# Patch loads on two queues, a column-halved patch embedding ahead of the weight products, and a query selector built by Pool

### What is the reference?

```python
patches = x.reshape(8, 3, 8, 16, 8, 16).transpose(0, 2, 4, 1, 3, 5).reshape(8, 64, 768)
embedded = patches @ Wp + bp                       # (8, 64, 64)
pos = relu(xy @ W1 + b1) @ W2 + b2
h = concatenate([embedded + pos, txt], axis=1)     # (8, 192, 64)
h = h + attn0(layernorm(h))      # products of small weights first (W_alpha with W_beta, ...)
h = h + ffn0(layernorm(h))       # attention with heads, then a mixture of 8 experts, top 2
h = h + attn1(layernorm(h))      # softmax(sum_u Wa[u] * tanh(q[i, u] + k[j, u] + bh[u])) @ z
h = h + ffn1(layernorm(h))       # a second mixture
```

### Which lines change?

The patches' six pieces go out alternately on the queues of SyncE and ScalarE, ahead of w64, the text rows (now on SyncE's queue) and c128. The identity leaves c128 and becomes a tile of its own, eyes, with two stacked 64x64 identities beside it. The embedding's even pieces add up in PSUM partitions 0 to 63 and its odd ones in 64 to 127; a product with the stacked identities adds the halves and transposes. It stands ahead of the weight products. The fills are reordered with hid first, and the waits are for the fills that are read. VectorE scales w64 after the first norm, and Pool spreads rep over LQ in eight copies, after its last work for the router.

```diff
-            for k in range(KC):
-                sp.dma_start(xP[:, k, :], patches[:, k, :]).then_inc(S["ld_x0" if k < KC // 2 else "ld_x1"], 16)
+            for k in range(0, KC, 2):
+                sp.dma_start(xP[:, k, :], patches[:, k, :]).then_inc(S["ld_x0"], 16)
+            sp.dma_start(eyes[:, :], eye_d).then_inc(S["ld_eye"], 16)
+            sp.dma_start(H[NPATCH:P, 0:NT:2, :], txt[:, 0:P - NPATCH, :].rearrange("b p d -> p b d")
+                         ).then_inc(S["ld_txt"], 16)
+            sp.dma_start(H[:, 1:NT:2, :], txt[:, P - NPATCH:TXT, :].rearrange("b p d -> p b d")
+                         ).then_inc(S["ld_txt"], 16)
             sp.dma_start(c128[:, :], c128_d).then_inc(S["ld_c"], 16)
...
-            fills = [(w64[D:128, :], 0.0), (GC[D:128, :], 0.0), (PB[D:128, :, :], 0.0), (TB[D:128, :], 0.0),
-                     (ms[D:128, :], 0.0), (TA[D:128, :], 0.0),
-                     (TA[D:D + 1, :], 1.0), (TB[D:D + 1, :], 1.0), (ms[D:D + 1, :], 1.0), (hid[D:D + 2, :], 1.0),
-                     (ones[:, :], 1.0), (mhalf[:, :], -0.5), (Vall[:, :, :, :], 0.0)]
+            fills = [(hid[D:D + 2, :], 1.0), (mhalf[:, :], -0.5), (GC[D:128, :], 0.0),
+                     (TA[D:128, :], 0.0), (TA[D:D + 1, :], 1.0), (PB[D:128, :, :], 0.0), (TB[D:128, :], 0.0),
+                     (TB[D:D + 1, :], 1.0), (ms[D:128, :], 0.0), (ms[D:D + 1, :], 1.0), (ones[:, :], 1.0),
+                     (w64[D:128, :], 0.0), (Vall[:, :, :, :], 0.0)]
...
+            pool.wait_ge(S["ld_b"], 64)
+            for b in range(B):
+                nc.gpsimd.tensor_copy(LQ[0:3 * U, b, :, :], rep[:, :].unsqueeze(1).to_broadcast([3 * U, NCH, 128])
+                                      ).then_inc(S["rep_ready"], 1)
...
+            for k in range(1, KC, 2):
+                act.dma_start(xP[:, k, :], patches[:, k, :]).then_inc(S["ld_x1"], 16)
             act.dma_start(w64[0:D, :], w64_d).then_inc(S["ld_w64"], 16)
...
+            act.wait_ge(S["emb_mm"], 1)
+            nc.scalar.copy(embS[:, :], bank(4, 128, B * NPATCH)).then_inc(S["emb"], 1)
             act.wait_ge(S["gmm"], 1)
-            act.wait_ge(S["filled"], FILLS)
+            act.wait_ge(S["filled"], 4)
...
+            norm(H, Z, "z1", "z1")
             dve.wait_ge(S["ld_w64"], 16)
             q0, v1 = W64["q"][0], W64["v"][0] + W64["v"][1]
             r0, w31 = W64["rw"][0], W64["w3"][0] + W64["w3"][1]
             V_.tensor_scalar(w64[0:D, q0:v1], w64[0:D, q0:v1], w("ln1")[0:D], None, ALU.mult)
             V_.tensor_scalar(w64[0:D, r0:w31], w64[0:D, r0:w31], w("ln2")[0:D], None, ALU.mult).then_inc(S["lnw_ready"], 1)
-
-            dve.wait_ge(S["ld_b"], 64)
-            V_.tensor_copy(LQ[0:3 * U, :, :, :].rearrange("p b c q -> p (b c) q"),
-                           rep[:, :].unsqueeze(1).to_broadcast([3 * U, B * NCH, 128])).then_inc(S["rep_ready"], 1)
...
+            pe.wait_ge(S["ld_x0"], 16 * (KC // 2))
+            pe.wait_ge(S["ld_x1"], 16 * (KC // 2))
+            pe.wait_ge(S["hid"], 1)
+            pe.wait_ge(S["filled"], 1)
+            for k in range(KC):
+                low = D * (k % 2)
+                mm(ps[low:low + D, 4, 0:B * NPATCH], wpT[:, k, :], xP[:, k, :], start=(k < 2), stop=(k == KC - 1),
+                   skip_group_check=True)
+            mm(ps[0:D, 4, 0:B * NPATCH].rearrange("p (b n) -> p b n", b=B), t66[:, :],
+               hid[:, :].unsqueeze(1).to_broadcast([D + 2, B, NPATCH]), start=False, stop=True,
+               skip_group_check=True).then_inc(S["emb_mm"], 1)
+
+            pe.wait_ge(S["emb"], 1)
+            pe.wait_ge(S["ld_eye"], 16)
+            for b in range(B):
+                last = mm(bank(5, NPATCH, B, D)[:, b, :], embS[:, b * NPATCH:(b + 1) * NPATCH], eyes[:, 128:NEYE])
+            last.then_inc(S["embT"], 1)
+
             pe.wait_ge(S["ld_w64"], 16)
             mm(bank(1, D, D), w("Wa")[0:D], w("Wb")[0:D])
...
-            pe.wait_ge(S["rep_ready"], 1)
+            pe.wait_ge(S["rep_ready"], B)
```

More of the change, by code:

```diff
@@ L64 @@
 _at = 0
-for _name, _n in (("ident", 128), ("qtab", N), ("cos", N), ("sin", N), ("head", NH), ("rank", NE), ("wo", D),
+for _name, _n in (("qtab", N), ("cos", N), ("sin", N), ("head", NH), ("rank", NE), ("wo", D),
                   ("w2", MT * D), ("was", RND * U), ("ba", 1), ("bh", 1), ("b1", NE), ("gamma", D), ("beta", D),
@@ L70, with early_fusion @@
 NC128 = _at
-def early_fusion(nc, patches, wpatch, txt, w64_d, wrrow, tok66, tok3, c128_d, b2_d, idb_d, sel_d, rep_d, mask_d, hot_d, out):
+NEYE = 128 + D
+def early_fusion(nc, patches, wpatch, txt, w64_d, wrrow, tok66, tok3, eye_d, c128_d, b2_d, idb_d, sel_d, rep_d, mask_d, hot_d, out):
     qrows = nc.dram_tensor("qrows", (2, B, 3, P, U), BF16, kind="Internal").ap()
@@ L80, in early_fusion @@
         S = {n: ctx.enter_context(nc.semaphore(n)) for n in (
-            "ld_x0", "ld_x1", "ld_txt", "ld_w64", "ld_dup", "ld_row", "ld_c", "ld_tok", "ld_b", "ld_b2", "ld_hot", "st_q", "ld_q0", "ld_q", "st_out",
+            "ld_x0", "ld_x1", "ld_txt", "ld_eye", "ld_w64", "ld_dup", "ld_row", "ld_c", "ld_tok", "ld_b", "ld_b2", "ld_hot", "st_q", "ld_q0", "ld_q", "st_out",
             "filled", "gc_ready", "gt_ready", "lnw_ready", "rep_ready", "dup_scaled", "w_lead", "w_rest", "w_mid", "w_parts",
@@ L108, in early_fusion @@
         c128 = sb("c128", [128, NC128])
+        eyes = sb("eyes", [128, NEYE])
         xP = sb("xP", [128, KC, B * NPATCH])
@@ L127, in c @@
             return c128[:, at:at + n]
-        ident = c("ident")
+        ident = eyes[:, 0:128]
         H = sb("H", [P, NT, D])
@@ L147, in early_fusion @@
         TB = sb("TB", [128, TOK])
-        embS = sb("embS", [D, B * NPATCH])
+        embS = sb("embS", [128, B * NPATCH])
         ZV = sb("ZV", [D, B * D])
@@ L374, in _ @@
             nc.scalar.copy(GT[:, :], bank(3, D, D)).then_inc(S["gc_ready"], 1)
-            act.wait_ge(S["emb_mm"], 1)
-            nc.scalar.copy(embS[:, :], bank(4, D, B * NPATCH)).then_inc(S["emb"], 1)
             def feature_major(dst, done, ready):
@@ L583, in norm @@
                 scaled(dst, name, ready[-1]).then_inc(S[done], 1)
+            dve.wait_ge(S["embT"], 1)
+            V_.tensor_copy(H[0:NPATCH, 0:NT:2, :], bank(5, NPATCH, B, D)).then_inc(S["h0"], 1)
+            dve.wait_ge(S["h0"], 1)
+            dve.wait_ge(S["ld_txt"], 32)
+            norm(H, Z, "z1", "z1")
             dve.wait_ge(S["ld_w64"], 16)
@@ L1044, in _ @@
             mm(bank(3, D, D), w("Wb")[0:D], w("Wa")[0:D]).then_inc(S["gmm"], 1)
[L1046 to L1056, removed]
             pe.wait_ge(S["ld_c"], 16)
[L1058 to L1061, removed]
             def transposes(src, ready, done, each=True):
@@ L1412, in _ @@
             mixed_to_tokens(3)
-_ARGS = ("patches", "wpatch", "txt", "w64", "wrrow", "tok66", "tok3", "c128", "b2", "idb", "sel", "rep", "mask", "hot")
+_ARGS = ("patches", "wpatch", "txt", "w64", "wrrow", "tok66", "tok3", "eye", "c128", "b2", "idb", "sel", "rep", "mask", "hot")
 def _layout(x, txt, L0_tok_Wp, L0_tok_bp, L0_tok_W1, L0_tok_b1, L0_tok_W2, L0_tok_b2, L0_attn_W_alpha,
@@ L1475, in _layout @@
             was[q, :, r, IB * r + q] = a(L1_attn_Wa)[:, 0]
-    cc = {"ident": np.eye(128, dtype=f), "qtab": np.where(first, cos, sin), "cos": cos, "sin": sin,
+    d["eye"] = np.concatenate([np.eye(128, dtype=f), np.tile(np.eye(D, dtype=f), (2, 1))], 1)
+    cc = {"qtab": np.where(first, cos, sin), "cos": cos, "sin": sin,
           "head": np.arange(128)[:, None] // 32 == np.arange(NH)[None],
```

### What did one profiled run look like?

The page is one execution under the profiler, slowest core; times in us unless marked ns, Lnnn a source line. Parts: engine busy times, 40 slices in busy tenths (PEclk is TensorE's granted clock), DMA queues, the critical chain, the costliest instruction groups (busy, mean ns, idle before and its releaser), DMA issues.

```text
span 467.5 us, 6809 instructions
## 1 busy us (share of the span) xinstructions
PE 345.0 (74%) x2591; PEld 206.4 (44%) x2591; DVE 237.6 (51%) x653; ACT 185.0 (40%) x379; POOL 95.6 (20%) x94
## 2 busy tenths in 40 slices
PE   0638529567574856989999996768989898865992
PEld 0217416356464644643444443524545454532561
DVE  0754642252636376864456694741242424368636
ACT  1012613023334143240222222149777878654640
POOL 8953187750202022000000021000010101010013
PEclk9957557875968585595999998659899989975997
DMA  8630000000000000000000000210000000000001
GB/s 216 180 82 1 1 0 0 1 1 1 0 0 0 0 2 0 1 0 1 0 2 0 0 0 1 26 27 1 0 3 1 1 0 2 1 1 1 0 1 34
DMA packets 9374, 6.93 MB, mean 15 GB/s; under 512 B 8114, under 2 KB 8245, under 8 KB 9091
## 3 DMA queue, kind: packets, MB, share of 16 engines
q1 hardware_dynamic: 7488, 4.74, 4.1%
q10 hardware_dynamic: 1379, 1.65, 1.6%
q0 software_dynamic: 480, 0.18, 0.3%
HBM read 6.06 MB, written 0.69 MB: 14 GB/s over the span
## 4 chain that ended last, share of the span: by engine, by line
PE 50%; DVE 22%; POOL 10%; ACT 10%; issue 5%; DMA 1%; POOLq 0%; SPq 0%; DVEq 0%; ACTq 0%
PE ps L232 45%; ACT SP_ L482 3%; PE ps L1128 3%; DVE SP_ L656 3%; ACT SP_ L412 2%; POOL rstd L301 2%; ACT SP_ L410 2%; POOL hid L290 2%; DVE stat L554 2%; DVE up_sb L641 1%; DVE nmx L649 1%; DVE mv L557 1%; DMA qrows<-qp 1%; DVE SP_ L655 1%; DVE Z L569 1%
## 5 line engine op out<-in xcount | busy, mean ns | idle before, releaser
L232 PE MATMUL ps<-xP,W 128*128 (+3 forms) x360 | 75.8, 360 | 5.9 <-ACT LQ_ L503 4.0
L482 ACT ACTIVATE SP_<-ps 128x1152 f32<-128x1152 f32 x64 | 68.4, 1129 | 23.6 <-PE ps L232 23.0
L298 POOL TENSOR_SCALAR rstd<-mv 96x4 f32<-96x4 f32 x20 | 7.6, 378 | 283.8 <-DVE mv L557 241.7
L232 PEld LDWEIGHTS ps<-xP,W 128*128 128x128 bf16 (+1 forms) x360 | 35.1, 107 | 37.8 <-issue 16.8
L232 PE MATMUL ps<-RH,LQ_ 102*128 102x384 bf16 x192 | 43.7, 357 | 10.0 <-DMA LQ_<-qrows 6.1
L436 ACT ACTIVATE up_sb<-ps 128x384 f32<-128x384 f32 (+1 forms) x44 | 21.5, 490 | 65.2 <-PE ps L232 64.6
L232 PE MATMUL ps<-SP_,c 128*32 128x192 f32 x768 | 41.2, 351 | 4.3 <-DVE headq L863 4.3
L232 PE MATMUL ps<-TB,headq 128*96 (+2 forms) x128 | 31.0, 387 | 7.3 <-POOL headq L328 5.7
L232 PEld LDWEIGHTS ps<-SP_,c 128*32 128x32 f32 x768 | 23.3, 115 | 19.2 <-issue 8.4
L232 PEld LDWEIGHTS ps<-RH,LQ_ 102*128 102x128 bf16 x192 | 16.0, 104 | 34.8 <-issue 15.1
L802 DVE TENSOR_TENSOR up_sb<-up_sb,ps 128x384 f32<-128x384 f32 (+1 forms) x33 | 18.2, 550 | 20.6 <-ACT up_sb L436 20.6
(11 more groups left out here) (256 smaller groups left out, 584.3 us busy)
## 6 DMA issues: line engine op xcount, KB each, us to landing
xP<-in_patches_dram SPq DMA_DIRECT2D x6, 256.0 KB, 8.3
c<-in_c_dram SPq DMA_DIRECT2D x1, 1195.0 KB, 16.6
w<-in_w_dram ACTq DMA_DIRECT2D x1, 1140.8 KB, 11.9
w<-in_w_dram SPq DMA_DIRECT2D x1, 936.2 KB, 7.1
out_dram<-Y SPq DMA_DIRECT2D x8, 48.0 KB, 1.6
qrows<-qp SPq DMA_DIRECT2D x2, 144.0 KB, 4.0
LQ_<-qrows SPq DMA_DIRECT2D x16, 18.0 KB
wpT<-in_wpatch_dram ACTq DMA_DIRECT2D x1, 192.0 KB
```

The lines of the kernel that those rows point to most:

```text
L232: return nc.tensor.matmul(out_, lhsT, rhs, start=start, stop=stop, **k)
L482: nc.scalar.activation(TH[:, r % 4, :, :], ps[:, 3 * (r % 2):3 * (r % 2) + 3, 0:CW], ACT.Tanh).then_inc(S["tanh"], 1)
```

### How long did it take before?

| what | value |
|---|---|
| median of three runs | 461.45 us (459.53 to 472.66) |
| span of the profiled execution | 467.5 us |
| busy: PE, DVE, ACT, POOL | 345.0, 237.6, 185.0, 95.6 us |
| chain that ended last, by engine | PE 50%, DVE 22%, POOL 10%, ACT 10% |
| moved in the first two of 40 slices (11.7 us each) | 216 and 180 GB/s |
| granted TensorE clock, 0 to 25 us, 25 to 48 us | 1.00, 0.63 of full speed |
| first layer norm's first row statistics | 28.94 us |

### Faster or slower?

The edit cost 2.5% of the run time.

| | before | changed |
|---|---|---|
| median | 465.84 us (459.53 to 472.66, 4 runs) | 477.77 us (470.95 to 479.57, 4 runs) |
| ratio to before | 1 | 1.0248, 95% interval 1.0155 to 1.0342 |
| span of the profiled execution | 467.5 us | 474.9 us |
| busy: PE, DVE, ACT, POOL | 345.0, 237.6, 185.0, 95.6 us | 339.8, 251.0, 184.9, 110.4 us |

A forecast was written before the change was run, and what follows sets the result against it. The prediction took the kernel's start to be bound by Pool's fills, not TensorE or the loads. A gain of 9.5 us there, minus 1 for the transposition, summed to about 8 us, giving 453.5 us, range 448.5 to 459.

The forecast's parts named there:

- The step that failed: Mixture of experts: Pool's copies of rep over LQ would fit into it; no separate cost was given.
- The slower branch: Mixture: Pool's copies at 2.3 ns a column, 56 us, hold VectorE up for a third: 472 us; slower chance 0.03.
- the gain at the start: Embedding: ends at 17 us against 26.47 before, a gain of 9.5, minus 1 for the transposition, about 8 us.
- the transposition: Embedding: as an ordinary float32 product of two passes, its 1.07 us may double: minus 1.
- the patches: Start loads: 1.5 MB of patches and 0.2 MB of weights take 8 us at 216 GB/s, landing at about 10.5 us.
- The fill of hid was the wait: Start: the seventh product waited until 24.74 us as hid's fill took 8.01 us; filling hid first removes that wait.
- The two column halves of the embedding: Embedding products: those on different column groups overlap on TensorE, saving one to three us.
- The seventh product: Embedding: taking 1.73 us at the low clock, it would end at 17 us with the halves.
- the gain at the start passes on to the end: Whole kernel: about 8 us reach the end undiminished, since the first norm heads a serial chain.
- VectorE's scaling of w64 did fit into its idle time: After the first norm: VectorE's scaling of w64 fits into its idle time; no separate cost was given.

### Why was the prediction wrong?

Forecast were 453.5 us, 8 less than the 461.45 us of the first three runs of the kernel before, and a slower kernel was given a chance of 0.03; measured were 477.77 us against 465.84, slower by about 2.5%.

**The main cause.** Pool's eight copies of the selector rep over LQ hold up VectorE in the router stage ahead of the mixture. Between the fourth quarter of the router's input and its logits less their maximum, the same VectorE instructions took 26.49 us instead of 8.30: 18.2 us lost on the path that sets the end (TensorE waited 13.92 us for the logits, instead of 0.70), against 9.4 us gained at the start. With one wait more, so that the copies begin only after the router, the stage took 8.30 us again and the kernel 453.49 us, 0.977 of the kernel before (interval 0.965 to 0.989), though its profiled run also had a higher clock in the mixture. With the selector copy back on VectorE the stage took 8.30 us as well.

**How Pool does it.** One copy of 2.885 us makes one VectorE operation wait till it ends: a copy of 0.26 us became 2.22, a cast of 0.36 us 2.81, a subtraction of two SBUF tiles of 0.55 us 2.97; a subtraction with an input in PSUM stayed at 0.54. With the same bytes copied in 64 pieces instead of 8 the router lost 5.3 us instead of 18.2. The Trainium skill says this in "SBUF — State Buffer", section "Who interferes with whom": VectorE's copies, casts and scalar operations in a two-port mode, and its operations on two SBUF inputs beside a Pool instruction that reads SBUF, contend for one port pair, and the loser "fully blocks (not throttle)". The traces agree, by the 2.2 to 3.0 us above and by the reductions, which that section leaves free and which kept their 0.28 us beside the 64 smaller copies.

**The step that failed** is that Pool's copies would fit into the mixture of experts, and so cost nothing on the path. In Pool's program they stand behind its last reciprocal root for the router, and that ended at 174.5 us, before the split of the router's input had begun; the mixture's first product ran at 201.6 us. They ran from 174.45 to 197.17 us, beside the split of the router's input, which is VectorE's most crowded work on SBUF and lies on the path. For the mixture itself the step holds: moved there, the copies lengthened none of VectorE's operations.

**The slower branch was foreseen in kind, not in form.** The prediction's case of a slower kernel had copies at 2.3 ns a column, 56 us of them, holding VectorE up in the mixture for a third of that, to 472 us. The copies ran at 0.94 ns a column (2.885 us for 3,072), and did their harm at another place and by whole instructions. That the third of 56 us, 19 us, comes near the 18.2 us lost is luck. The hold could be read before the change: in the kernel before, Pool's fill of hid, two rows by 64 columns, took 8.01 us beside VectorE's scaling of w64 and its copy of the selector. The prediction used that duration to explain the gain at the start, but did not ask what the exchange of roles does: there Pool waited for VectorE's 1.62 us scaling and its 6.54 us copy, here VectorE waits for Pool's copies.

**The start: right, with the transposition priced too high and the patches expected a microsecond too early.** The fill of hid was the wait, and it went from 8.01 to 0.14 us. The patches were expected at about 10.5 us, and the first product ran at 11.58. The two column halves of the embedding were to save one to three us; the twelve passes of its six products took 4.55 us instead of 6.74 (5.39 us in the run with the selector copy on VectorE). The Trainium skill, "TensorEngine Tiling (Array Packing)", section "Key Properties", says that tiles of the array work independently. The trace agrees: the weight loads of a pair of passes on the two halves stand 0.85 us behind those of the pair before (12.46, 13.31 and 14.16 us), as far apart as those of single passes at 16.24, 17.09 and 17.95 us in the kernel before. The seventh product ended at 16.97 us, forecast 17, in part by luck: the patches came 1.1 us late, and the seventh product took 1.02 us at a granted clock of 1.00 instead of 1.73 at 0.56. The transposition as an ordinary product was to cost 1 us more; it took 1.15 us against 1.07. The embedding entered H at 18.83 us instead of 28.22, a gain of 9.4 where 8 were forecast.

**That the gain at the start passes on to the end: right up to the router.** The gain was 9.6 us at the first attention maxima (86.31 against 95.92 us) and 9.8 us at the router's input. VectorE's scaling of w64 did fit into its idle time after the first norm: its longer part was held up by Pool's addition, 3.72 us instead of 1.62, but nothing on the path waited for it.

**What stays open.** The rest of the difference, a few us either way, goes with TensorE's granted clock. The mixture alone, with equal work on TensorE, took from 80.5 us at a clock of 1.00 to 89.6 us at 0.89 in five traces. So of the 15.6 us by which the kernel with the copies after the router lies under the one before, 9.4 are traced to the start, and 4.4 go with the clock in the mixture. Whether the 14 us in which TensorE idled in the router stage had a part in that is not known; with the selector copy back on VectorE the idle time was gone and the mixture still took 86.4 us, at 0.92.

### What carries over to other kernels?

Work given to Pool is not free because Pool is idle: ask what VectorE does in the same microseconds, and place copies where its operations read PSUM or reduce. Where they must run beside SBUF work, cut them short, since an operation of VectorE waits for one whole Pool instruction. In a profile such a hold stands in busy time, not in the waits: compare the mean duration of the same form in both traces.

### What did the runs show of the hardware?

The two engines took turns one to one, which had not been expected. In the changed kernel, between 174.45 and 197.17 us, exactly eight VectorE operations were lengthened (two of the router input's last quarter, and two each of copy, cast and subtraction), as many as Pool made copies, though Pool had its next copy ready each time. So eight copies of 22.7 us in all cost 18.2 us, nearly their full length. Turns are not a rule, though. In the kernel before, Pool's fill of hid was recorded from 15.14 us on, while VectorE scaled w64, and it ended at 23.15 us, after VectorE's next instruction as well, the copy of the selector that ended at 23.05. VectorE's scaling, in that timeline:

```profile
14.97 1.62 DVE L590 TENSOR_SCALAR w<-w 64x2728 f32<-64x2728 f32 x1
```

And the hold runs both ways: with the selector copy back on VectorE, a Pool fill of 1.37 us that had begun as VectorE's 6.56 us copy started ended 1.3 us after that copy did (17.49 against 16.18 us).
